# A graph network kernel: one set of one-hots made in the slot that uses it, span counts behind the units, and an early fill of the count stage

## The edit

The two sets of one-hots become one. It is made at the head of slots 0, 1 and 2, for the block that this slot begins to sum, ahead of the logits, with five semaphores so that TensorE can start on the first unit when its one-hot is there. Before, the sets took turns: the one for slot 0 was made in the middle of slot 2 (ahead of the first round at the start of the layer), the one for slot 1 in slot 0, and the one for slots 2 and 3 at the head of slot 2. The window pairs of the count matrix, of which one stood between the first two products, all come behind the units, and their keys are made in two calls of 2 and 2 or 3 pairs instead of 1 and the rest. The first two fills of the count stage move from the head of slot 2 to the end of slot 1. A unit's two gathers share one semaphore. The table of targets becomes 16-bit integers. The ring keeps its size; its memory now begins in the main stage, so its column of ones is written at the head of that stage.

```diff
-        dst_t = sb("dst_t", [P, TILES + UT])
+        dst_t = sb("dst_t", [P, TILES + UT], I16)
...
-        s_gath = [[[sem(f"unit_gathered{l}_{k}_{t}") for t in range(UT)] for k in range(RU)] for l in range(L)]
+        s_gath = [[sem(f"unit{k}_gathered{l}") for k in range(RU)] for l in range(L)]
...
-        s_ohset = sem("onehots_of_block_ready")
+        s_ones = sem("ring_ones_written")
+        s_ohset = [sem(f"onehots_of_unit{i}_ready") for i in (0, 1, 3, 5, 7)]
         s_ohr = sem("more_onehots_ready")
-        s_ohf = [sem(f"other_onehots{h}_free") for h in range(2)]
+        s_ohf = sem("other_onehots_free")
...
-                    nc.gpsimd.memset(ring[:, :, :, 2 * D:].bitcast(F32), 1.0)
...
-            onehot = mb("onehot", [P, 2, PLACES, UT, P], F32R)
+            ring = mb("ring", [P, RU, UT, ROW], F32R)
+            onehot = mb("onehot", [P, PLACES, UT, P], F32R)
...
+                    nc.gpsimd.memset(ring[:, :, :, 2 * D:].bitcast(F32), 1.0).then_inc(s_ones, 1)
...
                             for k in range(RU):
-                                for t in range(UT):
-                                    sp.wait_ge(s_gath[l][k][t], turn * 16 + 16)
+                                sp.wait_ge(s_gath[l][k], turn * (16 * UT) + 16 * UT)
                                 sp.sem_inc(s_landed[l], 1)
                                 if k % (RU // 2) == RU // 2 - 1:
...
-                    def compare_block(blk, h):
+                                take(dve, s_ohf)
+                                compare(unit_no(u), PLACES - 1).then_inc(s_ohr, 1)
+                            take(dve, s_ohf)
+
+                    def compare_block(blk):
 
                         lo, hi = units_of(dve, blk)
                         n = dve.snap(hi - lo)
-                        settle(nc.vector.tensor_scalar(nodes[:, h, :], node0[:], block_base[:, bass.ds(blk, 1)], None,
+                        settle(nc.vector.tensor_scalar(nodes[:], node0[:], block_base[:, bass.ds(blk, 1)], None,
                                                        ALU.add))
+                        compare(lo, 0).then_inc(s_ohset[0], 1)
                         with dve.If(n >= STRAIGHT):
-                            for i in range(1, STRAIGHT, 2):
-                                compare(h, unit_no(lo + i), i, 2)
+                            for i in range(1, STRAIGHT - 2, 2):
+                                compare(unit_no(lo + i), i, 2).then_inc(s_ohset[(i + 1) // 2], 1)
                         with dve.Else():
                             for i in range(1, STRAIGHT - 1):
                                 with dve.If(n > i):
-                                    compare(h, unit_no(lo + i), i)
-                        with dve.If(n > STRAIGHT):
-                            compare(h, unit_no(lo + STRAIGHT), STRAIGHT)
-                        compare(h, lo, 0).then_inc(s_ohset, 1)
-                        dve.reg_mov(others_from[h], lo + PLACES)
-                        dve.reg_mov(others_to[h], hi)
-
-                    def window_keys(dn, g, a, b, i):
-
+                                    compare(unit_no(lo + i), i)
+                            for i in range(1, STRAIGHT - 2, 2):
+                                dve.sem_inc(s_ohset[(i + 1) // 2], 1)
+                        with dve.If(n >= STRAIGHT):
+                            with dve.If(n > STRAIGHT):
+                                compare(unit_no(lo + STRAIGHT), STRAIGHT)
+                            compare(unit_no(lo + STRAIGHT - 2), STRAIGHT - 2, 2).then_inc(s_ohset[4], 1)
+                        with dve.Else():
+                            compare(lo, 0).then_inc(s_ohset[4], 1)
+                        dve.reg_mov(others_from, lo + PLACES)
+                        dve.reg_mov(others_to, hi)
+
+                    def window_keys(dn, g, i):
+
+                        a, b = (0, 2) if i == 0 else (2, PAIRS_IN[g])
                         take(dve, s_keyfree)
...
+                            window_keys(zero, 0, 1)
+                        compare_block(sparse_block(dve, zero, 0))
+                        compare_rest()
+                        take_mean(l, sparse_block(dve, zero, 0), 0)
                         with dve.Fori(0, rounds) as r:
                             dn = dense_no(dve, r)
                             dn1 = dense_no(dve, r + 1)
                             for k in range(ORDER):
                                 build = first and k in GROUP_AT
-                                if k == PER_ROUND - 1:
-                                    compare_block(sparse_block(dve, r, PER_ROUND), 0)
+                                if k < PER_ROUND:
+                                    compare_block(sparse_block(dve, r, k + 1))
+                                if k != PER_ROUND - 1:
+                                    compare_rest()
+                                take_logits(l)
+                                if first:
+                                    keep_z(block_of(dve, r, dn, k + 1), (k + 1) % 2)
                                 if build:
                                     g = GROUP_AT[k]
                                     of = dn if g else dn1
-                                    window_keys(of, g, 0, 1, 0)
-                                take_logits(l)
-                                if k != PER_ROUND - 1:
-                                    compare_rest((k + 1) % 2 if k < PER_ROUND else 0)
+                                    window_keys(of, g, 0)
+                                take_weights()
+                                if first and k:
+                                    split()
                                 if build:
-                                    window_keys(of, g, 1, PAIRS_IN[g], 1)
-                                take_weights()
-                                if first:
-                                    keep_z(block_of(dve, r, dn, k + 1), (k + 1) % 2)
-                                    if k:
-                                        split()
-                                if k == 0:
-                                    compare_block(sparse_block(dve, r, 2), 0)
-                                elif k == PER_ROUND - 1:
-                                    with dve.If(r + 1 < rounds):
-                                        compare_block(sparse_block(dve, r, PER_ROUND + 1), 1)
+                                    window_keys(of, g, 1)
                                 combine_half(0)
                                 take_mean(l, block_of(dve, r, dn, k + 1), (k + 1) % 2)
...
                                     elif not dense:
                                         load_counts(dn1, 0)
                                 if dense:
-                                    if not first:
-                                        take(act, s_ald, 3 * 16)
-                                    for g in range(4):
+                                    for g in range(2, 4):
                                         fill_stage(g)
                                 copy_mean()
                                 if dense:
@@ -1154,8 +1160,6 @@
                                 if build and GROUP_AT[k] == 0:
                                     take(act, s_ast, 16)
                                 exps()
-                                if build:
-                                    move_pair(GROUP_AT[k], 0)
                                 if dense:
                                     for g in range(6, 8):
                                         fill_stage(g)
@@ -1170,10 +1174,15 @@
                                         fill_stage(g)
                                 copy_z()
                                 if build:
-                                    for j in range(1, PAIRS_IN[GROUP_AT[k]]):
+                                    for j in range(PAIRS_IN[GROUP_AT[k]]):
                                         move_pair(GROUP_AT[k], j)
                                     if GROUP_AT[k] == PER_ROUND - 1:
                                         store_counts(dn)
+                                if k == PER_ROUND - 2:
+                                    if not first:
+                                        take(act, s_ald, 3 * 16)
+                                    for g in range(2):
+                                        fill_stage(g)
                                 begin(l)
                                 if not first or k == ORDER - 1:
...
-
-                    def few_units(l, head, h, bank):
-                        add(l, head, h, bank, 0)
+                            mm.then_inc(s_ohf, 1)
+
+                    def unit(l, head, bank, place):
+                        if place == 0 or place % 2:
+                            take(pe, s_ohset[(place + 1) // 2])
+                        add(l, head, bank, place, frees="own" if place < STRAIGHT - 1 else None)
...
                         logits_of(l)
                         product(0)
```

(122 more changed lines are left out.)

19 lines of the change are left out of this document (6 added, 13 removed).

## The computation

```
h = relu(layernorm(x))
for l in range(2):                                   # z starts as h
    weights = softmax(z @ envW[l] + envb[l])         # N x 4
    agg = scatter_mean(z[src], dst, N)               # N x 256
    combined = concat([agg, z])                      # N x 512
    outputs = einsum('nd,kdo->nko', combined, W[l]) + z[:, None, :]
    z = relu(einsum('nk,nko->no', weights, outputs))
out = x + z
```

## Where the time went without the edit

| | before |
|---|---|
| time, median of 3 runs | 2121.85 us (2119.43 to 2122.46) |
| time of the profiled execution | 2116.53 us |
| its span | 2113.7 us |
| TensorE matmuls busy | 1627.5 us (77%) |
| GpSimd busy | 1311.1 us (62%) |
| VectorE busy | 841.0 us (40%) |
| ScalarE busy | 479.0 us (23%) |
| idle time of TensorE ahead of the one-hot matmuls of line 1230 | 193.3 us |
| idle time of TensorE ahead of the count matmuls of line 1264 | 61.2 us |

### Its profile

One profiled execution on the slowest core, in us unless ns is written; L12 is line 12 of the kernel. 1 busy time (PEld: TensorE's weight loads), 2 busy tenths in 40 slices (PEclk: granted clock), 3 DMA queues, 4 the chain that ended last, 5 costly groups with the idle time before them and its releaser, 6 DMA issues. The chain is left out here.

```text
span 2113.7 us, 34988 instructions
## 1 busy us (share of the span) xinstructions
PE 1627.5 (77%) x7932; PEld 1110.2 (53%) x7933; DVE 841.0 (40%) x2004; ACT 479.0 (23%) x1092; POOL 1311.1 (62%) x1319
## 2 busy tenths in 40 slices
PE   2068788788887887887876478887887888798888
PEld 2045456455564564564544355665665565566555
DVE  5734444544544434444444022323333232333323
ACT  4312232232222222322322011211121121122112
POOL 3477557566575575575662576676667667666764
PEclk9999899898998998999988589999999999899999
DMA  6767557566575575675767976677667767776775
GB/s 201 245 190 234 153 174 227 168 203 198 156 227 175 161 234 161 191 217 152 222 182 264 309 221 212 202 221 227 201 192 228 219 196 213 223 212 203 224 220 150
DMA packets 193702, 433.62 MB, mean 205 GB/s; under 512 B 49731, under 2 KB 87902, under 8 KB 193619
## 3 DMA queue, kind: packets, MB, share of 16 engines
q0 software_dynamic: 102688, 336.11, 53.9%
q10 hardware_dynamic: 46200, 63.82, 8.5%
q1 hardware_dynamic: 44731, 32.90, 5.1%
HBM read 384.14 MB, written 48.57 MB: 205 GB/s over the span
## 5 line engine op out<-in xcount | busy, mean ns | idle before, releaser
L789 POOL DMA_INDIRECT ring<-zp_dram,gather_idx x1280 | 1269.3, 992 | 738.4 <-issue 288.7
L1230 PE MATMUL agg_ps<-ring,onehot 128*128 x1404 | 478.0, 367 | 193.3 <-PEq L96 192.0
L1230 PEld LDWEIGHTS agg_ps<-ring,onehot 128*128 128x128 f32 x1404 | 289.8, 206 | 308.0 <-issue 307.7
L1299 PE MATMUL mix_ps<-w_sb,turned_z 128*128 128x512 f32 x784 | 430.8, 646 | 0.0
L1299 PE MATMUL mix_ps<-w_sb,turned_m 128*128 128x512 f32 x784 | 415.2, 632 | 6.6 <-PEq L96 6.6
L1264 PE MATMUL agg_ps<-zp,stage 128*128 128x258 f32 x1176 | 358.7, 339 | 61.2 <-PEq L96 61.1
L1235 PE MATMUL agg_ps<-ring,onehot 128*128 x1404 | 385.7, 300 | 0.0
L928 DVE SCALAR_TENSOR_TENSOR mix<-mix_ps,wts,mix 128x256 f32<-128x256 f32 x392 | 189.0, 482 | 405.3 <-DVEq L96 376.3
L1235 PEld LDWEIGHTS agg_ps<-ring,onehot 128*128 128x128 f32 x1404 | 291.5, 208 | 40.2 <-issue 40.1
L1266 PE MATMUL agg_ps<-zp,stage 128*128 128x256 f32 x1176 | 301.0, 289 | 0.0
L1264 PEld LDWEIGHTS agg_ps<-zp,stage 128*128 128x128 f32 x1176 | 231.7, 197 | 117.6 <-issue 114.6
(11 more groups left out here) (159 smaller groups left out, 975.5 us busy)
## 6 DMA issues: line engine op xcount, KB each, us to landing
ring<-zp_dram,gather_idx POOLq DMA_INDIRECT x1280, 3.7
zp_dram<-zp SPq DMA_DIRECT2D x7, 1792.0 KB, 6.6
zp_dram<-parts ACTq DMA_DIRECT2D x49, 256.0 KB
a_dram<-counts_sb ACTq DMA_DIRECT2D x12, 784.0 KB, 4.8
zp<-zp_dram SPq DMA_DIRECT2D x5, 1792.0 KB, 18.8
counts_sb<-a_dram ACTq DMA_DIRECT2D x25, 272.0 KB
z_dram<-z_out ACTq DMA_DIRECT2D x49, 128.0 KB
z_in<-z_dram ACTq DMA_DIRECT2D x49, 128.0 KB, 4.4
```

Source lines behind the costliest of these rows:

```text
L789: pool.indirect_dma_start(out=ring[:, k, t, 0:2 * D].bitcast(F32), out_offset=None, in_=zp_dram[l], in_offset=bass.IndirectOffsetOnAxis(ap ...
L1230: mm = pe.matmul(agg_ps[:, bank, 0:D + 2], onehot[:, h, place, t, :], rows[:, :, D:2 * D + 2], start=place == 0 and t == 0, stop=True, ski ...
L1299: mm = pe.matmul(mix_ps[i][:, :], (turned_z, turned_m)[what][:, c, :], w[:, i * HALF:(i + 1) * HALF], start=what == 0 and c == 0, stop=wha ...
```

## On the chip

Run time went down by 2.8%.

| | before | after |
|---|---|---|
| time, median of 4 runs | 2120.64 us (2119.31 to 2122.46) | 2060.68 us (2057.44 to 2062.22) |
| ratio to before | | 0.9715 (0.9698 to 0.9732) |
| span of the profiled execution | 2113.7 us | 2055.6 us |
| idle time of TensorE ahead of the first count matmuls of a tile | 61.2 us | 6.4 us |
| idle time of TensorE ahead of the first one-hot matmuls of a tile | 193.3 us | 262.7 us |

A forecast was written before the change was run, and what follows sets the result against it. A round was taken as one stretch at the gather rate plus one at TensorE's, only the second counting; layer 2's 17 us and layer 1's 29 us saved make 46, taken as 40, hence 2082 us, range 2045 to 2125.

The forecast's parts named there:

- Layer 2, the fill: Layer 2, dense slot: the early fill removes TensorE's 3.53 us wait and slower matmuls behind it, saving about 5.0 us.
- Layer 2, the late one-hots: Layer 2, slot 0: the first unit's one-hot, made after VectorE's loop turns over, comes later, adding 3.6 us a round.
- Both steps of layer 2: Layer 2: 5.0 us saved in the dense slot less 3.6 us added at slot 0, over 12 rounds, 17 us saved.
- The fill: Layer 1, dense slot: the early fill removes TensorE's wait for the first filled count stage, saving about 1.6 us a round.
- The step at slot 0: Layer 1, slot 0: TensorE waits for one-hots, ready near 645.5, instead of window keys, roughly 646.3, saving 0.8 us.
- The step that counted the moved pairs as nothing: Count pairs stay the same work wherever they stand, and one more eviction queues behind the slot; counted as nothing.
- the predicted sum of 46 us: Both layers over 12 rounds each: 17 us saved in layer 2 plus 29 us in layer 1.
- A further reduction to 40 us: Dense slot: the 46 us saving taken as 40, for what ScalarE's later fills give back.
- The way to the slower side: ScalarE's further fills pace the dense slot anyway, late one-hots add 43 us, about 2165 us; slower given chance 0.20.

## Afterwards

### Why the prediction held, and where its terms missed

The main cause of the measured 60 us: the early fill of the count stage and the window pairs behind the units take 94 us away (a kernel with these two alone, beside its own kernel before: 2030.88 against 2125.4 us; the fill alone 53 us, the pairs alone 36 us), and the rest of the change, above all the single set of one-hots, whose first part is made only after VectorE's loop has turned, gives about 33 us of it back. These 33 us are a balance: with slot 0's one-hots made ahead of the turn and all else of the change kept, the kernel took 1970.12 us, so that the late one-hots cost some 90 us and the other parts of the change gain some 60. The 16-bit table of targets and the one semaphore for a unit's two gathers were not run alone; a compare took 621 ns in the mean before and 617 ns after, a gather 992 ns in both. The predicted time was 2082 us, within 2045 to 2125; measured were 2060.68 us, ratio 0.9715 (0.9698 to 0.9732).

What bounds the kernel. The prediction said that a round is one stretch at the gather rate and one at TensorE's rate, from the dense slot to the first unit of the next slot 0, and that only the second counts. That held in layer 2; in layer 1 the first stretch grew by 2.6 us as well. In layer 2 the single set holds back the first unit of slot 1 too (4.23 instead of 2.30 us behind its logits), and yet the stretch from slot 0's first unit to the end of slot 1 grew by only 0.4 us, from 33.22 to 33.58 us. With slot 0's one-hots alone made earlier, which touches the first unit of the second stretch and not that of slot 1, the kernel took 1970.12 us; there too slot 1's first unit came 4.25 us behind its logits, and the stretch took 33.14 us.

Layer 2, the fill: predicted 5.0 us a round, measured 5.7. TensorE's wait of 3.5 us for the first filled stage vanished (4.99 to 0.90 us from the logits to the first count matmul), and the stretch behind it lost 1.6 us, since the matmuls no longer ran at a granted clock of 0.50, that is 1.2 GHz, as they did for 5 us behind the wait. The fill did not get all of this alone: with nothing but the fill changed, TensorE met the unreleased one-hots of slot 2 instead (1.3 us), and the kernel took 2070.83 us.

Layer 2, the late one-hots: predicted 3.6 us a round, measured 3.8 (2.30 to 6.06 us behind the logits of slot 0). The step was right to count from VectorE's turn of the loop, and its size came out right by luck: it took the gap at the turn from the kernel before, 1.65 us, and about 2 us for the node numbers and one compare, where 2.33 us and 1.4 us were measured. Where there was no turn, the gap ahead of the node numbers was 0.46 us. By the records of VectorE's sequencer, 0.27 of the 2.33 us are the branch at the loop's end, and nearly all the rest are three loads of block numbers. Both steps of layer 2 together were to save 17 us over 12 rounds; measured were 15.

Layer 1 is where the sizes missed. The fill was put at 1.6 us a round and gave 1.1, because it queues behind the moves of the counts on ScalarE and 0.5 us of wait stays. The step at slot 0 was put at 0.8 us and gave 3.5 (9.49 to 5.99 us): it let the first one-hot be ready 8.6 us behind the logits, since it took VectorE's gap at the turn of the loop from the kernel before, 4.23 us, and allowed 2.7 us from there on. Measured were a gap of 2.61 us and 1.4 us from the node numbers to the first unit. The gap shrank at the branch: in the kernel before, VectorE's sequencer did nothing for 2.78 us behind it (638.35 to 641.13 us), and one 8 KB packet of the instruction queue q14 started in that time (639.32 us); in the kernel after it was 0.26 us, with no packet. The Trainium skill, page "Runtime: NRT & Kernel Launch", section "Instruction fetch mechanics", says that a taken branch to a target outside the fetched window forces a fetch before execution goes on. The trace agrees in that all eleven turns of layer 1 before have such a packet and a stop of 2.75 to 2.90 us, and no turn after has either.

The step that counted the moved pairs as nothing was wrong both ways, in layer 1: slot 3, where a pair in front had waited 1.3 us for its keys, became 1.8 us shorter, while the stretch from slot 0's first unit to the end of slot 1, with all pairs behind the last unit, became 2.6 us longer, 1.3 us of it behind that unit. Moving the pairs does not shorten slot 3 by itself: with the pairs alone moved and the keys made as before, it became 0.9 us longer, as TensorE waited 1.1 us for VectorE's copy into `z_in` and 1.7 us at the pairs; in the whole change these waits are 0 and 0.5 us.

In sum layer 1 gave 3.7 us a round, 45 us, against 29 predicted. That is where the difference to the predicted sum of 46 us lies, and that it is no larger is luck, as 2.7 and 1.8 us more saved stand against 0.5 us less saved and 2.6 us lost. A further reduction to 40 us, for later fills that would pace the dense slot, was not needed: TensorE's waits in that slot are 0.0 us in layer 2 after.

The way to the slower side, fills that pace the dense slot anyway with the late one-hots on top, did not come about, but the half of it that spoke of the late one-hots is real: it costs more than thought. With slot 0's one-hots ahead of the loop's turn the whole change would have given 0.9264 of the time before instead of 0.9715.

### What to carry to other kernels

Where two engines limit a loop in turn, find the stretch in which each of them is the limit, and count a saved or added wait only in its own stretch: the same late one-hots cost 3.8 us a round in one slot and at most 0.4 us in the next. Work that the first consumer of an iteration waits for should stand ahead of the turn of the producer's loop, not behind it; moving one set's compares over that turn took the kernel from 2060.68 to 1970.12 us, more than the whole change had gained. And a part of a change that removes a wait may only uncover the next one, one microsecond behind it, so a change of several parts is worth running part by part. A change can also add or remove loads of instructions in a loop, so compare the instruction queues of the two pages.

### What the runs showed of the hardware that was not expected

VectorE's gap between the last operation of a round and the first of the next was 4.23 us in layer 1 of the kernel before, 2.61 us in layer 1 after the change, and 1.65 and 2.33 us in layer 2, against 0.46 us between two slots with no turn between them. The records of VectorE's sequencer divide it. Behind the branch at the loop's end nothing ran for 2.75 to 2.90 us in layer 1 of the kernel before, and for 0.26 to 0.30 us in its layer 2 and in both layers after. The rest went into loads of block numbers from the table `plan`, some 0.7 us each with the handling of the number: two before, three after. In each of the long stops, eleven, one 8 KB packet of the instruction queue q14 started, and in none of the short ones. The kernels with the fill alone, the pairs alone, both, and slot 0's one-hots ahead of the turn show the same: 2.75 to 4.23 us with a packet in layer 1, 0.28 to 0.30 us without one in layer 2. The pages before and after show it in the packets of this queue (packets, MB, share):

```profile
q14 instruction: 70, 0.57, 0.1%
...
q14 instruction: 15, 0.12, 0.0%
```

The four other kernels have 70 packets too. Which part of the change took these loads out of the loop is not shown.

In the kernel after, the 3.53 us wait of TensorE in slot 0 of layer 2 was followed by a stretch at a granted clock of 0.50 (1.2 GHz) from 1319.86 to 1325.70 us, against 1.00 (2.4 GHz) in the stretches ahead of and behind it; no cost of it shows in the round, as the stretch from there to the end of slot 1, paced by GpSimd's gathers, grew by only 0.4 us (33.22 to 33.58 us).
